# Value projections spread over a fused transformer kernel, the first attention reordered, means summed in the addition

## The edit

STREAM loads v0 behind d2 and v1 behind q3. In the first attention, the scores of the second pair come ahead of the values of the first. The value products move: v0 into and behind the feed-forward part, v1 to the second layer norm's turn and into the first steps of the second attention. The additions to x ahead of the second and third layer norm also sum their result (`add_and_sum`), and the mean comes from that sum; the variance comes later, from the centered values. ScalarE makes the squares of q1 ahead of the copy of the turned q0.

```diff
-STREAM = (["k0", "k1", "v0", "g0", "u0", "g1", "u1", "d0", "g2", "u2", "d1", "d2", "v1", "q0", "q1"]
-          + [n for g in range(2, KVH) for n in ([f"q{g}"] + [f"o{g - 4}"] * (g > 3))]
+STREAM = (["k0", "k1", "g0", "u0", "g1", "u1", "d0", "g2", "u2", "d1", "d2", "v0", "q0", "q1", "q2", "q3", "v1"]
+          + [n for g in range(4, KVH) for n in (f"q{g}", f"o{g - 4}")]
...
-        KV_BANKS = 7, 6, 7, 6
+        KV_BANKS = 7, 6, 2, 6
...
# ScalarE
-            kv_copy(0)
             gelu0(0)
             gelu0(1)
+            kv_copy(0)
             kv_copy(1)
...
             ln_evac(1)
-            hi(4)
-            kv_copy(2)
-            hi(2)
+            hi(6)
...
             ln_evac(2)
-            kv_copy(3)
+            kv_copy(2)
...
             hi(units_ahead(0))
+            squares(1)
             turned_q(0)
-            squares(1)
...
                 hi(n - n // 3)
+                if s == 2:
+                    kv_copy(3)
...
# VectorE
+            def add_and_sum(into, other, at):
+
+                return V.tensor_tensor_reduce(out=into, in0=other, in1=into, scale=1.0, scalar=0.0, op0=ALU.add,
+                                              op1=ALU.add, accum_out=sums[:, at:at + 1])
...
-            def center(i, parts=1):
-
-                mean_of(i, parts)
+            def center(i):
+
+                dve.wait_ge(S["mean_ready"], i + 1)
                 for half in range(2):
                     cols = slice(half * HALF, (half + 1) * HALF)
                     V.tensor_scalar(xn[:, cols], x[:, cols], meanvar[:, 0:1], None, ALU.subtract).then_inc(S["xn_ready"], 1)
-                variance(i)
+                dve.wait_ge(S["xn_ready"], 2 * i + 2)
+                V.bn_stats(stats[:, 1], xn[:]).then_inc(S["squares_ready"], 1)
+                dve.wait_ge(S["squares_ready"], i)
+                V.bn_aggr(centered[:], stats[:, 1:2]).then_inc(S["centered_ready"], 1)
+                dve.wait_ge(S["centered_ready"], i)
+                V.tensor_scalar(vareps[:], centered[:, 1:2], EPS, None, ALU.add).then_inc(S["var_ready"], 1)
...
-                V.tensor_tensor(x[:, pair_cols(q)], out_masked[:, q], x[:, pair_cols(q)], ALU.add)\
-                 .then_inc(S["half0_ready"], 1)
+                add_and_sum(x[:, pair_cols(q)], out_masked[:, q], q).then_inc(S["half0_ready"], 1)
                 dve.wait_ge(S["half0_ready"], q + 1)
-                stats_of(q)
+                if q == 0:
+                    V.tensor_scalar(half_mean[:], sums[:, 0:1], 1.0 / D, None, ALU.mult).then_inc(S["half_mean_ready"], 1)
+                else:
+                    dve.wait_ge(S["half_mean_ready"], 1)
+                    V.tensor_scalar(meanvar[:, 0:1], sums[:, 1:2], 1.0 / D, half_mean[:], ALU.mult, ALU.add)\
+                     .then_inc(S["mean_ready"], 1)
...
             o_evac(0)
+            o_evac(1)
             out0(0)
-            o_evac(1)
             out0(1)
...
-            center(1, 2)
+            center(1)
...
-            add_to_x(DOWN_BANK, "d2")
+            dve.wait_ge(S["chunk_used"], used("d2"))
+            add_and_sum(x[:], ps[:, DOWN_BANK], 2).then_inc(S["x_ready"], 1)
             dve.wait_ge(S["x_ready"], 1)
-            stats_of()
+            V.tensor_scalar(meanvar[:, 0:1], sums[:, 2:3], 1.0 / D, None, ALU.mult).then_inc(S["mean_ready"], 1)
             center(2)
...
# TensorE
             scores_turned(0)
+            kv("k0", 2)
             scores_turned(1)
-            kv("k0", 2)
+            kv("k0", 3)
             turn_max(1)
-            kv("k0", 3)
-            times_v0(0)
+            kv("k1", 0)
             scores_turned(2)
             scores_turned(3)
-            kv("k1", 0)
+            times_v0(0)
+            kv("k1", 1)
+            times_v0(1)
             turn_raw(0)
-            kv("k1", 1)
+            turn_raw(1)
             turn_o0(0)
-            times_v0(1)
+            turn_o0(1)
+            out_patches(0)
+            out_patches(1)
             kv("k1", 2)
-            turn_raw(1)
-            out_patches(0)
             kv("k1", 3)
-            turn_o0(1)
-            kv("v0", 0)
-            out_patches(1)
-            kv("v0", 1)
...
             ln_turn(1)
-            kv("v0", 2)
-            kv("v0", 3)
             project("g0", 0)
...
             project("u2", 1)
+            kv("v0", 0)
             down(1, False, False)
             turn_gated(2, LASTW)
...
                 turn(KT_BANKS[n], lambda h: k_norm[:, 4 * n + h]).then_inc(S["kT_done"], 1)
+            kv("v0", 1)
             down(2, False, True, LASTW)
 
 
-            for p in range(3):
-                kv("v1", p)
+            kv("v0", 2)
+            kv("v0", 3)
             pe.wait_ge(S["kT_copied"], 2)
             ln_turn(2)
-            kv("v1", 3)
+            kv("v1", 0)
...
             q_parts(1, range(KC))
+            kv("v1", 1)
             turn_q(0)
...
                 if s == 2:
+                    kv("v1", 2)
+                    kv("v1", 3)
                     q_parts(4, range(2))
```

More of the change, by code:

```diff
@@ L107, in build @@
         stats = g_("stats", [P, 2, 6])
+        sums = g_("sums", [P, 4])
+        half_mean = g_("half_mean", [P, 1])
+        centered = g_("centered", [P, 2])
         meanvar = g_("meanvar", [P, 2])
@@ L182, in build @@
             chunk_used
-            stats_ready mean_ready var_ready ln_rstd xn_ready ln_turned hT_ready hT_hi_ready hT_lo_ready hi_ready lo_ready q_eps_ready
+            stats_ready half_mean_ready squares_ready centered_ready mean_ready var_ready ln_rstd xn_ready ln_turned hT_ready hT_hi_ready hT_lo_ready hi_ready lo_ready q_eps_ready
             sel_zero sel_built sel_ready ones_built key_ready lo_bias_ready mask_step_ready
@@ L523, in gated_low, with stats_of, mean_of @@
                 last.then_inc(S["gT_lo_ready"], 1)
[L525 to L533, removed]
+            def add_and_sum(into, other, at):
+                return V.tensor_tensor_reduce(out=into, in0=other, in1=into, scale=1.0, scalar=0.0, op0=ALU.add,
+                                              op1=ALU.add, accum_out=sums[:, at:at + 1])
+            def stats_of():
+                V.bn_stats(stats[:, 0], x[:]).then_inc(S["stats_ready"], 1)
+            def mean_of(i):
+                dve.wait_ge(S["stats_ready"], 1 if i == 0 else 2)
+                V.bn_aggr(meanvar[:], stats[:, 0:1]).then_inc(S["mean_ready"], 1)
                 dve.wait_ge(S["mean_ready"], i + 1)
@@ L800, in kv @@
                         pe.wait_ge(S["q_stack_ready"], 4)
+                    elif i == 2:
+                        pe.wait_ge(S["gated_ready"], 2)
                     else:
-                        pe.wait_ge(S[("k_copied", "v_copied")[i - 2]], 1)
+                        pe.wait_ge(S["gT_lo_ready"], turned_parts(2))
                 last = T.matmul(ps[:, KV_BANKS[i]], ctxT[:, p], stage[:, slot_of(name), p], start=p == 0, stop=p == KC - 1)
@@ L1002, in _ @@
             project("g1", 2)
-            pe.wait_ge(S["v_copied"], 1)
+            pe.wait_ge(S["k_copied"], 2)
             turn_gated(0)
```

## The computation

```python
x = x + L0_xattn(layernorm(x), ctx, mask)     # 8 heads of 8, within 4 patches of 128 columns, output through GELU
x = x + L0_ffn(layernorm(x), w_gate, w_up, w_down)      # 512 -> 1376 -> 512: down(silu(gate) * up)
x = x + L1_xattn(layernorm(x), ctx)           # 32 query heads, 8 key/value heads of 128, q and k RMS-normed
x = x + L1_ffn(layernorm(x), w12, b12, w3, b3)          # 512 -> 2 x 512 -> 512
# per core: x and ctx are 128 x 512 float32; layernorm has no weights, eps 1e-5
# L1_xattn: q = rms(h Wq^T) * q_norm_w, k = rms(ctx Wk^T) * k_norm_w, v = ctx Wv^T,
#           softmax(q k^T / sqrt(128) + mask) v, then Wo
```

## Baseline

| what | before |
|---|---|
| time, median of 3 runs | 183.57 us |
| profiled execution | 182.59 us, span of its slowest core 180.8 us |
| TensorE busy | 169.6 us (94%) |
| VectorE, ScalarE, GpSimd busy | 102.4, 86.9, 43.4 us |
| mean granted clock, cores 0 to 3 | 0.844, 0.831, 0.838, 0.838 |
| mean granted clock, cores 4 to 7 | 0.969, 0.979, 0.844, 0.838 |
| spans, cores 4 and 5 | 165.7, 165.6 us (all others 179.1 to 180.8) |
| DMA | 34.62 MB, mean 191 GB/s |

### Its profile

One profiled execution on the slowest core, in us unless ns is written; L12 is line 12 of the kernel. 1 busy time (PEld: TensorE's weight loads), 2 busy tenths in 40 slices (PEclk: granted clock), 3 DMA queues, 4 the chain that ended last, 5 costly groups with the idle time before them and its releaser, 6 DMA issues.

```text
span 180.8 us, 2213 instructions; the slowest of 8 cores (165.6 to 180.8 us)
## 1 busy us (share of the span) xinstructions
PE 169.6 (94%) x701; PEld 107.4 (59%) x701; DVE 102.4 (57%) x215; ACT 86.9 (48%) x180; POOL 43.4 (24%) x40
## 2 busy tenths in 40 slices
PE   7998999799999899999899999999999998979982
PEld 2575466345889774437786786867666654633340
DVE  2479325594796924664999996838458350220011
ACT  3452264399364083528687958575355711040110
POOL 8100000310072000044144573709045140010000
PEclk9999699988888888888888888888888888856888
DMA  5889999999999999999958266642000000000001
GB/s 153 120 179 404 312 326 341 321 301 320 288 337 337 350 337 350 330 335 339 330 145 319 89 232 216 248 141 98 0 0 0 0 4 0 0 0 0 0 0 58
DMA packets 7694, 34.62 MB, mean 191 GB/s; under 512 B 1410, under 2 KB 2690, under 8 KB 4100
## 3 DMA queue, kind: packets, MB, share of 16 engines
q1 hardware_dynamic: 7394, 34.45, 58.4%
q10 hardware_dynamic: 290, 0.04, 0.1%
HBM read 34.22 MB, written 0.26 MB: 191 GB/s over the span
## 4 chain that ended last, share of the span: by engine, by line
PE 73%; issue 8%; DMA 6%; DVE 5%; POOL 3%; ACT 1%; SPq 1%; POOLq 0%; DVEq 0%; ACTq 0%
PE ps L786 22%; PE ps L803 9%; PE ps L781 8%; PE ps L782 8%; PE ps L783 8%; PE ps L809 6%; DMA stage<-in_weights 6%; PE ps L1037 4%; PE ps L1050 3%; POOL rq L310 2%; PE ps L898 1%; POOL prob L315 1%; PE ps L985 1%; DVE q_norm L696 1%; DVE qsum L688 1%
## 5 line engine op out<-in xcount | busy, mean ns | idle before, releaser
L505 DVE TENSOR_TENSOR w_lo<-stage,w_hi 128x1024 fp32r<-128x1024 f32 (+2 forms) x34 | 43.3, 1306 | 0.0
L329 ACT ACTIVATE w_hi<-stage 128x1024 fp32r<-128x1024 f32 (+2 forms) x34 | 33.0, 1009 | 5.1 <-PE ps L783 5.1
L786 PE MATMUL ps<-stage,hT 128*128 128x512 f32 x48 | 27.1, 729 | 0.0
L315 POOL TENSOR_TENSOR prob<-prob,rden 128x512 f32<-128x512 f32 x8 | 14.6, 1819 | 27.9 <-DVE rden L710 27.9
L786 PEld LDWEIGHTS ps<-stage,hT 128*128 128x128 f32 x48 | 11.0, 232 | 15.0 <-issue 14.3
L781 PE MATMUL ps<-w_hi,hT_hi 128*128 128x512 f32 (+1 forms) x40 | 19.6, 490 | 0.0
L786 PE MATMUL ps<-stage,oT 128*128 128x512 f32 x32 | 18.3, 702 | 0.5 <-ACT oT L329 0.5
L803 PE MATMUL ps<-stage,ctxT 128*128 128x512 f32 x32 | 18.2, 677 | 0.2 <-DMA stage<-in_weights 0.2
L310 POOL TENSOR_TENSOR rq<-qvar,neghalf 128x4 f32<-128x4 f32 x8 | 10.0, 1245 | 32.4 <-DVE qvar L691 32.2
L782 PE MATMUL ps<-w_hi,hT_lo 128*128 128x512 f32 (+1 forms) x40 | 16.7, 418 | 0.0
L783 PE MATMUL ps<-w_lo,hT_hi 128*128 128x512 f32 (+1 forms) x40 | 16.6, 416 | 0.0
(11 more groups left out here) (137 smaller groups left out, 268.5 us busy)
## 6 DMA issues: line engine op xcount, KB each, us to landing
stage<-in_weights SPq DMA_DIRECT2D x28, 1024.0 KB, 14.7
stage<-in_weights SPq DMA_DIRECT2D x2, 704.0 KB, 26.6
stage<-in_weights SPq DMA_DIRECT2D x4, 256.0 KB, 10.7
stage<-in_weights SPq DMA_DIRECT2D x1, 768.0 KB, 16.1
x<-in_x SPq DMA_DIRECT2D x1, 256.0 KB, 2.7
wst<-in_wst SPq DMA_DIRECT2D x1, 256.0 KB, 3.4
ctx_nat<-in_ctx SPq DMA_DIRECT2D x1, 256.0 KB, 5.2
ctxT<-in_ctxT SPq DMA_DIRECT2D x1, 256.0 KB, 7.8
```

The source lines that it names most:

```text
L315: V.tensor_tensor(prob[:, g % 2], prob[:, g % 2], rden[:, g % 2].unsqueeze(2).broadcast_to([P, GROUP, P]), ALU.mult)\
L329: return nc.scalar.activation(o, i, ACT.Copy)
L505: V.tensor_tensor(w_lo[:, at, a:b, :w], stage[:, at, a:b, :w], w_hi[:, s, a:b, :w].bitcast(F32), ALU.subtract).then_inc(S["lo_ready"], 1)
L786: last = T.matmul(o, src[0], stage[:rows, slot_of(name), p, cols], start=start, stop=stop)
```

## Timing with the edit

The edit saved 7.3% of the run time.

The kernel after took a median of 170.95 us in four executions (171.17, 183.91, 169.14, 170.74 us) against 183.71 us before (183.35 to 183.87), ratio 0.9274, 95% interval 0.9199 to 0.935. I had forecast 181.4 us. Twelve more executions of the same kernel in a later measurement, on chip 9, gave 181.14 us against 182.53 us before, ratio 0.9929 (0.9888 to 0.9969). The ratios leave out executions of the slower state, where one die took clearly longer than the other; the medians hold all of them. To read the two results one has to know the granted clock of each core, so it is told for every run.

What follows compares the result with a forecast made beforehand. TensorE, busy 94% of the span, was taken to set the time, so only filled idle time could gain. Terms of -1.2, -0.7, -1.0 and +0.8 us gave -2.1 us: 181.4 us predicted, range 180.0 to 182.9 us.

Steps and rivals of the forecast that it cites:

- the forecast side: The whole kernel's time: predicted faster than before, at a chance of 0.84, with 0.09 within 0.3% and 0.07 slower.
- The only clock term that was weighed: Denser start: clock falls some 4 us sooner, ScalarE delays TensorE in the steady part; end 184.5 us, chance of slower 0.07.
- The start of the first gate product: First feed-forward product after the first attention: some 4.6 us sooner, 1.2 us beyond the moved value projections.
- The idle time around the down products and around q0 and q1: Second and third down product: value projections cover 0.7 us; q0 and q1: earlier squares and a value projection cover 1.0 us.
- behind it TensorE is full: Steady part, 93 to 145 us: TensorE has no idle time, so nearly all of the 2.1 us gain is kept.
- All terms together: Sum over the kernel: -1.2 - 0.7 - 1.0 + 0.8 = -2.1 us.
- the slower place of four products: Four moved value projections run at clock 0.81, taking 1.05 us each and costing 0.8 us more in all.

## Looking back

### Why the prediction was wrong, and what in it was right

**The main cause of the measured time is the granted clock.** In the first measurement of the kernel after, three of four executions had no pair of cores whose clock fell to 0.81 of 2.4 GHz near 37 us (at 32 to 38 us in the traces that show this fall). They took 169.14 to 171.17 us; the fourth had two such pairs and took 183.91 us. The kernel before had such pairs in its profiled execution (six cores at 0.831 to 0.844, two at 0.969 and 0.979). In a kernel with v1's first part moved behind q1, one execution had cores of 160 us at clock 0.98 beside cores of 177 us at 0.84. With the kernel after run twelve times more, on chip 9, every execution had low pairs (39 of 48), and it took 181.14 us against 182.53 us, 0.8% less. So the gain of 7% is for the most part that of executions without a fall, and the gain that the program brings at an equal, low clock is 1.4 us (median span of low cores 179.8 us before, 178.4 us after). That the measured time lay on the forecast side by so much owes nothing to the forecast's terms.

**The step that failed.** The prediction took the clock of 0.81 behind 38 us as given for both kernels and summed only idle time, so its range, 180.0 to 182.9 us, left out the case in which all eight cores keep the clock. The page of before held the sign: cores 4 and 5 ran the same program in 165.7 and 165.6 us at a clock of 0.97. A kernel whose cores take either 165 or 180 us has two likely times, and a range around one of them says nothing of the other. The only clock term that was weighed, as the way to a slower time, was a fall some 4 us earlier, together with TensorE waiting in the steady part. On chip 9 the fall did come earlier (36.0 to 36.6 us on four cores, 32.1 to 32.5 us on the others, before 37.7 to 38.2 us), but the steady part had no idle time and the kernel was not slower.

**What decides a fall is not settled.** The order of the first attention alone does not keep the clock up: it left 18 of 24 pairs low, 12 of them early. A long row of plain float32 products ahead of the first gate product was my next theory; with v0 moved away, 1 of 16 pairs fell early, with two parts of v0 moved ahead of the layer norm's turn, none of 20. But four such products put back at that place gave only 3 of 16. The kernel after, the one with v1's first part behind q1, and that one with four products more ahead of q0 are one program up to 62 us, so they should fall near 37 us alike; in three separate measurements they gave 2 of 16, 4 of 16 and 10 of 16, and on chip 9 together 87 of 104. So for one program the counts vary more from one set of executions and chip to another than by what was changed. The kernel before was steadier: 16 of 28, 15 of 28 and 44 of 68 on three chips. Whether the change lowers the share of early falls on some chips stays open, and so does the cause of the fast first measurement; on chip 9, with the most executions, the change did not lower it (39 of 48 against 44 of 68).

**The sum, at one clock.** The start of the first gate product was said to come 4.6 us sooner, 1.2 us more than the 3.44 us of work taken out. On the low cores it came 3.4 us sooner (median start 35.4 us in six cores before, 32.0 us in eight cores after, on chip 9), so nothing beyond the moved work. The pause just ahead of it did shrink, from 1.27 to 0.54 us, but the reordered first attention has two new pauses of 0.23 and 0.52 us on all eight cores, in which TensorE waits for the first attention's output on VectorE. My term was read from the slowest core of before, where g0 began at 36.26 us, behind a stretch at half the clock (0.50 at 19 to 21 us) that the other low cores did not have (they began at 35.2 to 35.6 us). The idle time around the down products and around q0 and q1 was filled as said: the 0.47, 0.24, 0.30 and 0.75 us, together 1.76 us, are gone on all eight cores. That behind it TensorE is full, so that such a gain is kept, is right: from 93 to 145 us it was busy for 52.00 of 52 us in both (core 1), and from the first product of probabilities and values (94.49 and 94.32 us on core 0) to the end both took 84.6 us. All terms together were to give 2.1 us; low cores showed 1.4 us with the wait for v1, and 1.5 and 2.4 us on two chips without it (178.3 against 179.8, 177.5 against 179.9). The terms as the traces have them (0 for the start, 1.76 us filled, 0.8 us lost to the slower place of four products, still an estimate from 1.05 and 0.86 us each) make 1.0 us without the wait, so 0.5 to 1.4 us are not accounted for. Part of it can be the place of the fall: 2.0 to 2.7 us behind the start of the first gate product before, 3.6 to 4.5 us on four cores after and 0.1 to 0.7 us on the other four. No run separates this.

**The term that was left out.** v1 was moved in the load order behind q0 to q3, yet its first part stands ahead of q0 in TensorE's program. It waited 2.8 to 5.7 us for its weights on cores at the full clock and 0 to 1.8 us at the low one, where TensorE comes there later (at 66 to 68 us where it waited, against 62 to 65 us). At the full clock the wait had a second price: the clock fell to 0.50 during it on all eight traced cores, and the next 3.3 to 6.1 us of work ran at that level, which I estimate at 1.6 to 3.0 us more. I had looked at the rate of use and not at the arrival of each tile. With that part moved behind q1, cores that kept the clock took a median of 160.6 us against 163.9 us before on the same chip, and 161.8 against 165.1 us on another: the idle time filled by the change is worth 3.3 us there. The kernel after, with the wait, took 166.2 us against 165.1 us. At the full clock the change is thus a loss of 1 us by its program, by that one wait and the clock behind it; with the part behind q1 it is a gain of 3.3 us.

**The late part of the change may do more than fill idle time.** Kernels with the means and the q1 squares of before and all of v1 ahead of q0 (the kernel before and the three made from it) had falls near 82 us as well: of 96 pairs still at the full clock, 33. Kernels with the late part of the change had none in 62. In the eight traced cores that fell so, the clock fell inside the second of two pauses of TensorE, 1.07 and 1.3 us, around the normalising of q0 and q1, which the late part fills. Sixteen traced cores with the same two pauses kept the clock, so the pauses do not decide it alone, and that they cause it was not tried by itself.

### What to carry to other kernels

Look at span and granted clock core by core before anything is summed: where cores of one program differ by 15 us by the clock alone, the measured median is a draw between two times, a forecast needs a chance for each, and kernels are compared core pair by core pair at an equal clock, over many executions and more than one chip. When a tile is moved back in the load order, compare its landing with its first use in the program, at the highest clock that a core may have; here a wait of 5 us also took the clock to 0.50 for the work behind it. Where a term is read from one core, see that the stretch ahead of it ran at the same clock as on the others.

### What the runs showed of the hardware that I had not expected

The clock falls in pairs of neighbouring cores: of 352 pairs, counted once per execution, 227 were low, and in none was one core low and the other not. Pairs fell alone; one execution of the kernel with v1 behind q1 had only cores 2 and 3 at 0.85 and 0.84 and all others at 0.98 or more. The level that a fallen core kept is 0.81. A second low level, 0.50, is another thing: it came for a few us at a time, on cores of either kind, among other places at 19 to 22 us on three cores of before, in the last feed-forward part and, in the kernel after, at the wait for v1.

The Trainium skill, TensorE: Matmul & The Clock Gate, section "Seeing it yourself", tells of a limiter that takes the clock to 13/16 for a whole die once a third core of it runs dense matmuls, and holds it while the load lasts.
